# Gathering 128 rows instead of 125 in two edge stages of a graph network

## What was changed

The index tiles `node` and `other` get 128 partitions and are set to 0 by VectorE before the indices are written into their first 125 partitions. The tiles that the GIN gathers and the first self-loop gathers write (`xd`, `xs`, `self_v`) get 128 partitions as well, and these 301 gathers take 128 indices; the last three fetch row 0 of the table and nothing reads them. All readers take the first 125 partitions, as before. The GAT gathers, which use the same index tiles, are cut to 125 partitions, and all scatters are unchanged.

```diff
--- before.py
+++ after.py
@@ -623,6 +623,10 @@
             ch = Chain(dve, s_v)
             dve.memset(nxt[:, :, :], -1.0).then_inc(s_m, 1)
             dve.memset(nxt_far[:, :], 0.0).then_inc(s_m, 1)
+            for meta in env["meta"]:
+                ch.go(dve.memset(meta["node"][:, :], 0.0))
+                ch.go(dve.memset(meta["other"][:, :], 0.0))
+            ch.done()
             dve.wait_ge(s_dma, 96)
             ch.step(dve.tensor_tensor(env["srec"][1][:, :, :], env["srec"][1][:, :, :], far[:, :, :], ALU.add))
             ch.step(dve.tensor_tensor(nxt[:, 1, :], nxt[:, 1, :], nxt_far[:, :], ALU.add))
@@ -645,9 +649,9 @@
                 ch.step(dve.tensor_tensor(emit[:, T:T + 1], emit[:, T:T + 1], lead[:, T - 1:T], ALU.mult))
                 ch.step(dve.tensor_scalar(emit[:, T:T + 1], emit[:, T:T + 1], 1.0, None, ALU.add))
                 ch.step(dve.tensor_copy(meta["emit"][:, :], emit[:, :]))
-                ch.step(dve.tensor_copy(meta["node"][:, 0:T], k))
-                ch.step(dve.tensor_copy(meta["node"][:, T:T + 1], k[:, 0:1]))
-                ch.step(dve.tensor_copy(meta["other"][:, 0:T], r[:, :, 1 - key]))
+                ch.step(dve.tensor_copy(meta["node"][0:P, 0:T], k))
+                ch.step(dve.tensor_copy(meta["node"][0:P, T:T + 1], k[:, 0:1]))
+                ch.step(dve.tensor_copy(meta["other"][0:P, 0:T], r[:, :, 1 - key]))
                 ch.step(dve.tensor_scalar(tmp[:, :], emit[:, :], -float(DROP), float(DROP), ALU.mult, ALU.add))
                 ch.step(dve.tensor_tensor(tmp[:, 0:T], tmp[:, 0:T], k, ALU.add))
                 ch.step(dve.tensor_tensor(tmp[:, T:T + 1], tmp[:, T:T + 1], k[:, 0:1], ALU.add))
@@ -674,7 +678,7 @@
 
     ph = Phase(nc, "gin")
     meta, rec, gram, carry = env["meta"][0], env["srec"][0], env["gram"], env["meta"][0]["carry"]
-    xd, xs = ph.sb("xd", [P, RING, F]), ph.sb("xs", [P, RING, F])
+    xd, xs = ph.sb("xd", [128, RING, F]), ph.sb("xs", [128, RING, F])
     msg, hs = ph.sb("msg", [P, RING, F]), ph.sb("hs", [P, RING, F])
     acc, lead = ph.sb("acc", [P, RING, F]), ph.sb("lead", [P, F])
     am, both, hrow = ph.sb("am", [P, RING, F]), ph.sb("both", [P, RING, F + 4]), ph.sb("hrow", [P, RING, F])
@@ -713,13 +717,13 @@
                 s = at.slot(RING)
                 act.wait_ge(s_d[s], at.uses(RING, 16, 16))
                 wait(act, s_acc, at.count(1, 1 - RING))
-                act.activation(msg[:, s, :], xd[:, s, :], ACT.Copy, scale=rec[:, at.col, 2]).then_inc(s_msg, 1)
+                act.activation(msg[:, s, :], xd[0:P, s, :], ACT.Copy, scale=rec[:, at.col, 2]).then_inc(s_msg, 1)
 
             def scaled(at):
                 s = at.slot(RING)
                 act.wait_ge(s_s[s], at.uses(RING, 16, 16))
                 wait(act, s_both, at.count(1, 1 - RING))
-                act.activation(hs[:, s, :], xs[:, s, :], ACT.Copy, scale=env["onep"][0:P, :]).then_inc(s_hs, 1)
+                act.activation(hs[:, s, :], xs[0:P, s, :], ACT.Copy, scale=env["onep"][0:P, :]).then_inc(s_hs, 1)
             run_stages(act, [(1, message), (1, scaled)], T + 1)
 
         @block.vector
@@ -1450,8 +1454,8 @@
                 wait(pool, s_t, at.count(1, 1 - RING))
                 wait(pool, s_u, at.count(1, 1 - LONG))
                 if not at.is_lead:
-                    dram.gather(xd[:, s, :], env["XX"], meta["other"][:, at.col], s_d[s])
-                dram.gather(xs[:, l, :], env["XX"], meta["node"][:, at.col], s_s[l])
+                    dram.gather(xd[:, s, :], env["XX"], meta["other"][0:P, at.col], s_d[s])
+                dram.gather(xs[:, l, :], env["XX"], meta["node"][0:P, at.col], s_s[l])
 
             def put_x2(at):
                 s = at.slot(RING)
@@ -2210,7 +2214,7 @@
 
 
 
-def self_scores(nc, env, V, ends, edge, loop, top):
+def self_scores(nc, env, rows, V, ends, edge, loop, top):
 
     ph = Phase(nc, "self1")
     meta, carry = env["meta"][1], env["meta"][1]["carry"]
@@ -2225,7 +2229,7 @@
             dram = Rows(ph, pool, N)
 
             def fetch(at):
-                dram.gather(V[:, at.col, :].rearrange("p o f -> p (o f)"), env["XP"], meta["other"][:, at.col], s_rows)
+                dram.gather(rows[:, at.col, :].rearrange("p o f -> p (o f)"), env["XP"], meta["other"][:, at.col], s_rows)
             run_unrolled(pool, [(0, fetch)], T)
             pool.wait_ge(s_rows, 16 * T)
 
@@ -2443,9 +2447,10 @@
 
 def self_loops(nc, env, d, ends):
     with ExitStack() as ctx:
-        V = ctx.enter_context(nc.sbuf_tensor("self_v", [P, T, FA], F32))
+        rows = ctx.enter_context(nc.sbuf_tensor("self_v", [128, T, FA], F32))
+        V = rows[0:P]
         edge, loop, top, most = (ctx.enter_context(nc.sbuf_tensor(f"self_{n}", [P, T, H1], F32)) for n in ("edge", "loop", "top", "most"))
-        self_scores(nc, env, V, ends, edge, loop, top)
+        self_scores(nc, env, rows, V, ends, edge, loop, top)
         segment_max(nc, env, "selfm", top, most, H1)
         self_sums(nc, env, d, V, edge, loop, most)
 
@@ -2479,7 +2484,7 @@
         env["Y2"] = env["XX"].rearrange("n f -> (n f)")[N * F:2 * N * F].rearrange("(c p n) -> c p n", c=NCH, p=128)
         meta = [{
             "same": sb(f"same{k}", [P, T]), "lead": sb(f"lead{k}", [P, T + 1]), "lead_end": sb(f"lead_end{k}", [P, T]), "emit": sb(f"emit{k}", [P, T + 1]),
-            "node": sb(f"node{k}", [P, T + 1], I32), "other": sb(f"other{k}", [P, T], I32),
+            "node": sb(f"node{k}", [128, T + 1], I32), "other": sb(f"other{k}", [128, T], I32),
             "write": sb(f"write{k}", [P, T + 1], I32), "carry": sb(f"carry{k}", [P, P]),
         } for k in range(2)]
         env["meta"] = meta
```

## What the kernel has to compute

```python
edge_index = jnp.stack([src, dst])
x = _layernorm(x + _L0_gnn_ref(x, src, dst, edge_weight, ...))     # GIN
...
x = _layernorm(x + _L3_gnn_ref(x, edge_index, ...))                # self loops

def _L0_gnn_ref(x, edge_row, edge_col, edge_vals, eps, W1, b1, ...):
    msgs = edge_vals[:, None] * x[edge_col]
    agg = jax.ops.segment_sum(msgs, edge_row, num_segments=n)
    h = (1.0 + eps[0]) * x + agg
    ...

def _L3_gnn_ref(x, edge_index, W, att_src, att_dst, bias):
    ...
    xp = (x @ W).reshape(n, H, C)
    a_src = jnp.einsum('nhc,hc->nh', xp, att_src)
    a_dst = jnp.einsum('nhc,hc->nh', xp, att_dst)
    alpha = jax.nn.leaky_relu(a_src[src] + a_dst[dst], negative_slope=0.2)
    ...
    msg = xp[src] * w[..., None]
```

## Baseline

| what | value |
|---|---|
| time, median of 2 runs | 4451.27 us (4445.07 to 4457.47) |
| span of the profiled execution, the core's first to last instruction | 4452.6 us |
| POOL busy in the span | 2920.4 us (66%), 2826 instructions |
| PE / DVE / ACT busy in the span | 3421.2 / 3237.9 / 2716.9 us |
| software DMA queue (the gathers and scatters of POOL) | 173824 packets, 162.17 MB |
| GIN edge stage, gathers and scatters (627 to 1100 us) | POOL busy 380.5 of 473.0 us, DVE 183.8, ACT 102.1, PE 206.9 |
| gathers of the first self-loop stage (3968 to 4131 us) | POOL busy 122.0 of 163.0 us, all other engines under 8 us |

### Its profile

How to read it: one execution, slowest core, us unless ns; L and a number is a source line. 1 busy time by engine, 2 the same in 40 slices (tenths; PEclk the granted TensorE clock), 3 DMA queues, 4 the chain that set the end, 5 groups by cost and what they waited for, 6 DMA issues and landing times. The chain is left out here.

```text
span 4452.6 us, 92084 instructions
## 1 busy us (share of the span) xinstructions
PE 3421.2 (77%) x17524; PEld 2592.3 (58%) x17524; DVE 3237.9 (73%) x11747; ACT 2716.9 (61%) x6436; POOL 2920.4 (66%) x2826
## 2 busy tenths in 40 slices
PE   4899934444999998999999877777679858840687
PEld 2799932222788886666666555555478735530465
DVE  7788843333555565999999978988867787730798
ACT  0588822221566665899999867877867736630476
POOL 0366658887343433788888978888777646767476
PEclk9999965555999999999999977777799979975799
DMA  1688833332454444888888633333344447753344
GB/s 55 174 236 238 237 92 80 79 79 71 148 165 158 164 161 150 264 265 269 264 268 265 212 85 99 97 98 98 98 120 124 104 132 211 213 152 82 99 135 115
DMA packets 437548, 685.41 MB, mean 154 GB/s; under 512 B 171062, under 2 KB 284588, under 8 KB 437396
## 3 DMA queue, kind: packets, MB, share of 16 engines
q1 hardware_dynamic: 263572, 521.77, 38.2%
q0 software_dynamic: 173824, 162.17, 15.2%
HBM read 352.28 MB, written 339.16 MB: 155 GB/s over the span
## 5 line engine op out<-in xcount | busy, mean ns | idle before, releaser
L1097 POOL TENSOR_TENSOR mlp_r_parts<-mlp_r,mlp_r_parts 128x500 fp32r<-128x500 f32 x200 | 253.4, 1267 | 401.3 <-ACT mlp_r_parts L1083 392.2
L1238 PE MATMUL nodes_xp<-w_self,nodes_x3T 128*125 128x256 f32 x1600 | 443.2, 400 | 46.0 <-DVE nodes_elu L1346 46.0
L791 PE MATMUL gram<-gin_both,gin_am 125*128 125x257 f32 x404 | 206.0, 665 | 267.2 <-DVE gin_both L774 254.8
L1238 PEld LDWEIGHTS nodes_xp<-w_self,nodes_x3T 128*125 128x125 f32 x1600 | 268.0, 187 | 111.2 <-ACT nodes_x3T L1277 39.4
L791 PEld LDWEIGHTS gram<-gin_both,gin_am 125*128 125x128 f32 x404 | 118.1, 322 | 355.0 <-issue 323.7
L1122 DVE BATCH_NORM_STATS2 mlp_stats<-mlp_y 128x500 f32 (+1 forms) x200 | 136.3, 681 | 253.9 <-ACT mlp_y L1073 253.9
L179 POOL DMA_INDIRECT by_src<-rank_recs,rank_place x100 | 119.7, 1197 | 290.5 <-DVE rank_recs L512 289.9
L1392 POOL TENSOR_TENSOR nodes_v<-nodes_elu,nodes_x 125x512 f32<-125x512 f32 x200 | 253.5, 1268 | 79.4 <-ACT nodes_x L1270 40.4
L1036 PE MATMUL mlp_y<-mlp_hT,mlp_w 128*128 128x500 f32 x1200 | 296.6, 396 | 1.6 <-DVE mlp_hT L1116 0.8
L1036 PE MATMUL mlp_y<-mlp_r_parts,mlp_w 128*128 128x500 f32 x1200 | 287.4, 388 | 0.8 <-ACT mlp_y L1073 0.8
L572 PE MATMUL gram<-rank_xc 125*128 125x257 f32 (+1 forms) x1600 | 279.1, 328 | 0.0
(11 more groups left out here) (426 smaller groups left out, 11810.3 us busy)
## 6 DMA issues: line engine op xcount, KB each, us to landing
XX<-mlp_y SPq DMA_DIRECT2D x100, 500.0 KB
nodes_y<-XX SPq DMA_DIRECT2D x100, 500.0 KB
rank_xin<-x SPq DMA_DIRECT2D x100, 448.0 KB
XP<-rank_xc SPq DMA_DIRECT2D x100, 448.0 KB
mlp_h<-XP SPq DMA_DIRECT2D x100, 448.0 KB
nodes_x<-x SPq DMA_DIRECT2D x100, 448.0 KB
XX<-nodes_x SPq DMA_DIRECT2D x100, 448.0 KB
out<-nodes_out SPq DMA_DIRECT2D x100, 448.0 KB
```

The costliest lines, as they stand in the source:

```text
L791: mm = pe.matmul(gram[:, m, 0:F + 1], am[:, s, 128 * m:128 * m + 128], both[:, s, 0:F + 1], start=False, stop=True, skip_group_check=True)
L1097: pool.tensor_tensor(rp[:, s, 1, m, :], r[:, s, m, :], rp[:, s, 0, m, :], ALU.subtract).then_inc(s_rp, 1)
L1238: pe.matmul(xp[:, b, j, :], x3T[:, s, k, P * j:P * j + P], w_self[:, k, 0:F], start=(k == 0), stop=False)
```

## A guess before measuring

The prediction took GpSimd's issuing of indirect DMAs as the bound in both stages. Saving 0.04 us a gather over 301 gathers gave 12 us, with at most 6 us from landing; likeliest 4437 us, range 4370 to 4475.

## Measured

The kernel now needs 1.8% less time.

The kernel after takes 4375.77 us (median of 2 runs, 4374.04 to 4377.50) against 4451.27 us before: a ratio of 0.9822, 95% interval 0.9806 to 0.9838. The profiled execution took 4377.50 us and spans 4374.8 us, 77.8 us less than before.

What follows compares the result with a forecast made beforehand.

Steps and rivals of the forecast that it cites:

- The bound: GIN and self-loop stages: GpSimd's issuing of indirect DMAs sets the pace; change worth 301 times one gather's time difference.
- The size: All 301 changed gathers: a small gain of 0.04 us a gather on GpSimd, 12 us in all.
- the even split among 16 engines: Changed gathers: 128 rows might be quicker to lay out than 125, each 0.1 us saved a gather giving 30 us.
- Time by rows: Changed gathers: if time grew with rows, 10 ns a row, 30 ns a gather, 9 us in all.
- The way to the slower side: Changed gathers: more DMA engines cost GpSimd about 0.1 us more each, 30 us, 4481 us; slower by over 2% had 0.03.
- Landing: Rows may arrive sooner, hidden by four buffers except at stage ends: at most some 3 us in each stage, 6 us.
- The memsets of the index tiles: Before the GIN gathers: they run while VectorE would wait for its loads anyway.

## Afterwards

### Why the direction and the range held, and the size did not

**The main cause.** The kernel became 75.5 us faster (4451.27 to 4375.77 us, ratio 0.9822, 0.9806 to 0.9838) because GpSimd needs 0.946 us for a self-loop gather of 128 rows and 1.211 us for one of 125, and in both changed stages GpSimd's instructions, one behind the other with gaps of 0.30 us, are the bound. Summed over the 301 gathers GpSimd's busy time fell from 377.8 to 303.2 us, 74.6 us of the 77.8 us by which the profiled span shrank.

**Why more rows cost less.** What GpSimd's time follows is the longest share when the rows are split evenly over at most 16 DMA engines: 128 rows make 16 shares of 8, 125 rows only 5 shares of 25. With eight row counts side by side in the self-loop stage, GpSimd took 0.933 us for 112 rows, 0.984 for 120, 0.997 for 126, 1.011 for 100, 1.211 for 125, but 2.148 for 97 and 2.548 for 127, both primes. With all 301 gathers at 127 rows the kernel took 4963.77 us. The Trainium skill, "DMA: Bandwidth & Descriptors", section "Why a DMA increments its semaphore by 16 and not by 1" (How many engines (k)), states that a DMA uses the largest number of engines up to 16 that divides the slowest dimension, here the rows; the order of these times agrees with the rows per engine that this gives, at all eight counts. That GpSimd's time grows with the share because the unused engines are given as many fillers as the others get rows is inferred from the records of the DMA (about 127 packets for a gather of 125 rows, 48 for one of 128) and from the slope of some 13 ns for each row of the longest share; what GpSimd's program does inside is not seen.

**The bound, right.** The prediction took GpSimd's issuing as the bound of both stages and priced the change as 301 times the difference of one gather. With the 128-row gathers kept and a fill put behind each of them on GpSimd, the kernel took 4439.95 us: the rows still landed as quickly, and 64 of the 75.5 us were gone. Two gathers and a scatter with gaps of 0.30 us still make up the GIN tile of 4.28 us after.

**The size, wrong.** The prediction took a saving of 0.04 us a gather, 12 us in all, and named the even split among 16 engines only as a case in which each 0.1 us saved would be 30 us. That term measured 74.6 / 301 = 0.25 us a gather. The rows of the kernel before held no second row count to price it with, but its DMA view had a hint: about 127 packets a gather in the self-loop stage, 92 of them under 512 bytes, for 125 rows. A gather of 128 rows came with 48, 16 of them under 512 bytes, and GpSimd's time fell with them. The likeliest time, 4437 us, was therefore 61 us too high. The result lies near the lower end of the range of 4370 to 4475 us, which leaves room for 0.27 us a gather, and at a ratio of 0.9822 it is only just within 2%: that both held owes more to their width than to the working, and is partly luck.

**Time by rows, ruled out.** One case that the prediction left open was time that grows with the number of rows, at 1.22/125 = 10 ns a row and 9 us in all. It was measured otherwise: 128 cost less than 125, and 97 more.

**The way to the slower side, the wrong way round.** The prediction's strongest way to a slower kernel was that handing rows to more DMA engines costs GpSimd about 0.1 us a gather. The opposite holds: 5 shares cost 1.211 us and 16 shares of nearly the same rows 0.946 us.

**Landing, right.** The prediction put the sooner landing at about 3 us in each stage at most. In the GIN tile it went from 3.07 to 2.12 us behind the gather's end, hidden by the ring of buffers, and at the end of the self-loop stage from 3.2 to 1.9 us, which is paid once. The memsets of the index tiles were hidden, as predicted: they ran from 596.6 to 597.1 us, 0.14 us each, and behind them VectorE still waited 16.30 us for its loads, where it was 16.42 us before. The first GIN gather came 2.0 us later than before, but 1.75 us of that stood already at VectorE's first instruction of the stage that writes the indices, ahead of the memsets (596.52 against 594.77 us).

**Given back and gained beside it.** In the self-loop stage two stops of 3.9 us between gathers disappeared, and VectorE's wait at the barrier behind the stage grew from 1.0 to 7.2 us; the two nearly cancel. With the fill behind each gather of 128 rows that wait was 7.2 us as well, and with the self-loop gathers back at 125 rows it was 1.0 us. At the end of the GIN stage the wait grew from 6.5 to 10.1 us. What ends these waits stays open.

### What to carry to other kernels

Before tuning around indirect gathers on GpSimd, factor the row count: for the rows of about 1 KB here, what its instruction costs goes by the longest share when the rows are split by their largest divisor up to 16, so 112 or 128 rows are cheap, 125 dear, and a prime such as 97 or 127 very dear. Padding with unused rows pays where it shortens the share and GpSimd sets the pace; where another engine is the bound, the same saving should only become idle time, which no run here tried. Scatters of more than 125 rows, and the 401 gathers of 125 rows in the attention and GAT stages, were not tried either. In the profile, look at the packets of a gather: many more than the rows need, most of them tiny, are a sign of an uneven split.

### What the runs showed of the hardware that was not expected

- The small packets have a pattern. With 100 rows each gather left 20 records of four rows, 10 of two, 12 of 16 bytes, 6 of 8 and 16 of 4 bytes: ten engines with 4 + 4 + 2 rows, six with fillers grouped in the same way, and 16 increments.
- GpSimd stops from time to time when gathers follow each other with nothing between. With 125 rows stops of 3.9 us came every 39 gathers, with 127 rows stops of about 8 us came every 7 gathers, and with 128 rows there was none in 100 gathers. Count one descriptor on each engine for each row of the share and one for the increment: 39 x 26 = 1014 and 7 x 128 = 896 fit a store of about a thousand descriptors an engine that must drain before more go in; at 9 a gather, 100 gathers stay below it. The self-loop stage with eight row counts bears this out: it stopped after 42, 7 and 44 gathers, at 969, 896 and 944 descriptors by the same count, and each time the next gather would have made it 1024 or more. All these stops fit one limit between 1014 and 1023. It is still an inference from where the stops fall, and the GIN stage, with waits and scatters between its gathers, shows no such stops even with 127 rows, which this does not explain.
- The gains per gather differ within the GIN stage: 0.31 us for the gather into xs and 0.17 us for the one into xd, against 0.265 us in the self-loop stage, where GpSimd works almost alone. Why is open.
